# A Toeplitz matrix read back from DRAM: four heads interleaved in two transfers instead of one transfer per head

### Which function is being tuned?

```python
K = 2.0 * jnp.einsum('hn,hnl->hl', Ct, jnp.exp(P)).real      # [32 heads, 512]
y = jnp.fft.irfft(jnp.fft.rfft(u, n=2*L) * jnp.fft.rfft(K, n=2*L)[None], n=2*L)[..., :L]
y = (y + u * D[:, None]) * mask[:, None, :]
h = jax.nn.silu(y @ w1.T) * (y @ w3.T)                       # 512 -> 1792, twice
x = x + h @ w2.T
...
```

### Which lines change?

The kernel in DRAM is laid out with the head as the innermost index, so one row of 4 heads by 256 channels is 4 KB in one piece. The read is two transfers, of channels 0 to 255 and 256 to 511 of all heads. `t_raw` holds what lands as it lies, [channel, head]; ACT and DVE split it in four operations of the same size as before, each for one half of the channels and a pair of heads, reading in the order of `t_raw` and writing into `t_hi` and `t_lo` by head, as these were. TensorE takes the first two lag blocks of all heads, then the last two; DVE makes all four low parts ahead of its masks. Two filler matmuls less run while the read is under way. `t_raw` and the zeros move to other places in SBUF.

```diff
-TOEPLITZ = [(h, slice(0, L)) for h in range(HPC)]
+PIECES = [slice(0, L // 2), slice(L // 2, L)]
+PAIRS = [slice(0, HPC // 2), slice(HPC // 2, HPC)]
+TOEPLITZ = [(at, pair) for at in PIECES for pair in PAIRS]
-BUSY_WRITE, BUSY_READ, BUSY_MASK = 11, 22, 8
+BUSY_WRITE, BUSY_READ, BUSY_MASK = 11, 20, 8
-    kern = nc.dram_tensor("kern", [COPIES * HPC, KROW], F32, kind="Internal").ap()
+    kern = nc.dram_tensor("kern", [COPIES, KROW * HPC], F32, kind="Internal").ap()
-        t_raw = early.enter_context(nc.sbuf_tensor("t_raw", [P, HPC, L], F32))
+        t_raw = shifted.enter_context(nc.sbuf_tensor("t_raw", [P, L, HPC], F32))
+    def head_last(t):
+        return t.rearrange("p h q -> p q h")
...
-            sp.dma_start(kern[:, P - 1:KROW].rearrange("h (a b) -> a h b", b=NB),
-                         k_f[:].rearrange("a r (h b) -> a (r h) b", b=NB)).then_inc(kern_in, 16)
+            sp.dma_start(kern[:, (P - 1) * HPC:].rearrange("r (a x) -> a r x", x=NB * HPC), k_f[:]).then_inc(kern_in, 16)
             sp.wait_ge(kern_zero, 16)
             sp.wait_ge(kern_in, 16)
-            for i, (h, at) in enumerate(TOEPLITZ):
-                sp.dma_start(t_raw[:, h, at], bass.AP(tensor=kern.tensor, offset=h * KROW + at.start,
-                                                      ap=[[COPIES, P // COPIES], [HPC * KROW + 1, COPIES], [1, at.stop - at.start]])).then_inc(in_t[i], 16)
-            for i in range(len(TOEPLITZ)):
+            for i, at in enumerate(PIECES):
+                shifted_rows = bass.AP(tensor=kern.tensor, offset=at.start * HPC,
+                                       ap=[[COPIES * HPC, P // COPIES], [(KROW + 1) * HPC, COPIES], [1, (at.stop - at.start) * HPC]])
+                sp.dma_start(t_raw[:, at].rearrange("p q h -> p (q h)"), shifted_rows).then_inc(in_t[i], 16)
+            for i in range(len(PIECES)):
                 sp.wait_ge(in_t[i], 16)
             for n in range(EARLY, RING):
                 load_slot(n)
...
-            pk = PK[0:NA, 0:HPC * NB].rearrange("a (h b) -> a h b", b=NB)
+            pk = PK[0:NA, 0:HPC * NB].rearrange("a (b h) -> a h b", h=HPC)
...
-            for h in range(HPC):
-                ...
-                for d in range(KB):
-                    lag_block(d, t_hi, a_hi4, t_high)
-                    lag_block(d, t_hi, a_lo4, t_high)
-                for d in range(KB):
-                    last = lag_block(d, t_lo, a_hi4, t_low, d == KB - 1)
-                last.then_inc(conv_done, 1)
+            for g in range(len(PAIRS)):
+                heads = range(HPC)[PAIRS[g]]
+                pe.wait_ge(t_high, g + 1)
+                for h in heads:
+                    lag_blocks(h, 0, t_hi, (a_hi4, a_lo4))
+                pe.wait_ge(t_low, g + 1)
+                for h in heads:
+                    lag_blocks(h, 0, t_lo, (a_hi4,))
+            for h in range(HPC):
+                if h % (HPC // 2) == 0:
+                    pe.wait_ge(t_low, len(PAIRS) + h // (HPC // 2) + 1)
+                lag_blocks(h, 1, t_hi, (a_hi4, a_lo4))
+                lag_blocks(h, 1, t_lo, (a_hi4,)).then_inc(conv_done, 1)
...
-                h, at = TOEPLITZ[i]
-                act.wait_ge(in_t[i], 16)
-                act.activation(t_hi[:, h, at], t_raw[:, h, at], ACT.Copy).then_inc(t_high, 1)
+                at, pair = TOEPLITZ[i]
+                act.wait_ge(in_t[i // len(PAIRS)], 16)
+                act.activation(head_last(t_hi[:, pair, at]), t_raw[:, at, pair], ACT.Copy).then_inc(t_high, 1)
...
-                dve.tensor_tensor(t_lo[:, h, at], t_raw[:, h, at], t_hi[:, h, at].bitcast(F32), ALU.subtract).then_inc(t_low, 1)
+                dve.tensor_tensor(head_last(t_lo[:, pair, at]), t_raw[:, at, pair], head_last(t_hi[:, pair, at]).bitcast(F32),
+                                  ALU.subtract).then_inc(t_low, 1)
...
-            toeplitz_low(0)
-            toeplitz_low(1)
+            for i in range(len(TOEPLITZ)):
+                toeplitz_low(i)
             after(n_mask)
             mask(0)
-            toeplitz_low(2)
             mask(1)
-            toeplitz_low(3)
```

More of the change, by code:

```diff
@@ L150, in build @@
         marg = tables.enter_context(nc.sbuf_tensor("marg", [P, HPC * NG + HPC], F32))
-        k_f = tables.enter_context(nc.sbuf_tensor("k_f", [NA, COPIES, HPC * NB], F32))
+        k_f = tables.enter_context(nc.sbuf_tensor("k_f", [NA, COPIES, NB * HPC], F32))
+        zeros = tables.enter_context(nc.sbuf_tensor("zeros", [COPIES, (P - 1) * HPC], F32))
     w_t = sb("w_t", [P, KB, L])
@@ L180, in build @@
     drow, dm, onehot = sb("drow", [1, HPC]), sb("dm", [1, HPC, NB]), sb("onehot", [1, NA])
-    zeros = sb("zeros", [COPIES * HPC, P - 1])
     len_i, len_f, cmask = sb("len_i", [P, BATCH], I32), sb("len_f", [P, BATCH]), sb("cmask", [P, KB, BATCH])
-    with ExitStack() as early:
-        t_raw = early.enter_context(nc.sbuf_tensor("t_raw", [P, HPC, L], F32))
     with ExitStack() as early:
@@ L195, in build @@
     lmask = sb("lmask", [P, RB, BATCH])
+    with ExitStack() as shifted:
+        t_raw = shifted.enter_context(nc.sbuf_tensor("t_raw", [P, L, HPC], F32))
     r_f = sb("r_f", [P, 2, RB, TOK])
@@ L220, in build @@
     in_w = [sem(f"in_w{i}") for i in range(RING)]
-    in_t = [sem(f"in_t{i}") for i in range(len(TOEPLITZ))]
+    in_t = [sem(f"in_t{i}") for i in range(len(PIECES))]
     kern_zero, kern_in, out_done = sem("kern_zero"), sem("kern_in"), sem("out_done")
@@ L303, in _ @@
             sp.wait_ge(consts_set, 1)
-            sp.dma_start(kern[:, 0:P - 1], zeros[:]).then_inc(kern_zero, 16)
+            sp.dma_start(kern[:, 0:(P - 1) * HPC], zeros[:]).then_inc(kern_zero, 16)
             sp.dma_start(len_i[:], bass.AP(tensor=length.tensor, offset=0, ap=[[0, P], [1, BATCH]])).then_inc(in_len, 16)
             sp.wait_ge(kf_ready, 1)
-            sp.dma_start(kern[:, P - 1:KROW].rearrange("h (a b) -> a h b", b=NB),
-                         k_f[:].rearrange("a r (h b) -> a (r h) b", b=NB)).then_inc(kern_in, 16)
+            sp.dma_start(kern[:, (P - 1) * HPC:].rearrange("r (a x) -> a r x", x=NB * HPC), k_f[:]).then_inc(kern_in, 16)
             sp.wait_ge(kern_zero, 16)
             sp.wait_ge(kern_in, 16)
-            for i, (h, at) in enumerate(TOEPLITZ):
-                sp.dma_start(t_raw[:, h, at], bass.AP(tensor=kern.tensor, offset=h * KROW + at.start,
-                                                      ap=[[COPIES, P // COPIES], [HPC * KROW + 1, COPIES], [1, at.stop - at.start]])).then_inc(in_t[i], 16)
-            for i in range(len(TOEPLITZ)):
+            for i, at in enumerate(PIECES):
[3 more added lines that the diff above has]
+            for i in range(len(PIECES)):
                 sp.wait_ge(in_t[i], 16)
@@ L431, in _, with lag_blocks @@
             pe.wait_ge(xr_lo, 1)
-            arrivals = {(h, at.start): i + 1 for i, (h, at) in enumerate(TOEPLITZ)}
-            for h in range(HPC):
[L434 to L440, removed]
-                for d in range(KB):
-                    lag_block(d, t_hi, a_hi4, t_high)
-                    lag_block(d, t_hi, a_lo4, t_high)
-                for d in range(KB):
-                    last = lag_block(d, t_lo, a_hi4, t_low, d == KB - 1)
-                last.then_inc(conv_done, 1)
+            def lag_blocks(h, i, blocks_of_t, inputs):
+                sums = CONV[h][:, 0:KB * BATCH].rearrange("p (k b) -> p k b", b=BATCH)
+                for d in range(i * KB // 2, (i + 1) * KB // 2):
+                    for x in inputs:
+                        last = pe.matmul(sums[:, d:KB], blocks_of_t[:, h, block(d)], x[:, 0:KB - d, h],
+                                         start=(d == 0 and x is a_hi4 and blocks_of_t is t_hi),
+                                         stop=(d == KB - 1 and blocks_of_t is t_lo), skip_group_check=True)
+                return last
+            for g in range(len(PAIRS)):
[6 more added lines that the diff above has]
+                    lag_blocks(h, 0, t_lo, (a_hi4,))
+            for h in range(HPC):
+                if h % (HPC // 2) == 0:
+                    pe.wait_ge(t_low, len(PAIRS) + h // (HPC // 2) + 1)
+                lag_blocks(h, 1, t_hi, (a_hi4, a_lo4))
+                lag_blocks(h, 1, t_lo, (a_hi4,)).then_inc(conv_done, 1)
             def gate_up(n, c, mv_hi, mv_lo, halves=None):
@@ L684, in _ @@
             high_part(BY_ACT, 0)
-            for i in range(HPC):
+            for i in range(len(TOEPLITZ)):
                 toeplitz_high(i)
```

### What does the profiler show before the change?

How to read it: one execution, slowest core, us unless ns; L and a number is a source line. 1 busy time by engine, 2 the same in 40 slices (tenths; PEclk the granted TensorE clock), 3 DMA queues, 4 the chain that set the end, 5 groups by cost and what they waited for, 6 DMA issues and landing times.

```text
span 176.7 us, 3755 instructions; the slowest of 8 cores (173.8 to 176.7 us)
## 1 busy us (share of the span) xinstructions
PE 166.4 (94%) x1261; PEld 151.2 (86%) x1262; DVE 128.0 (72%) x256; ACT 110.4 (63%) x228; POOL 5.8 (3%) x30
## 2 busy tenths in 40 slices
PE   6768998999999999999999999999999999999980
PEld 1223498999999999999999999999999999998770
DVE  3789676878999997963699966696666677104584
ACT  3549455688599999977484775516654856315172
POOL 3540000000000000000000000000000000000000
PEclk9999999999999999999999999999999999999999
DMA  2572819999965557787299999635730000000003
GB/s 27 127 301 66 213 22 278 273 314 319 361 208 182 178 184 237 267 267 271 69 313 284 269 336 344 244 98 221 265 127 0 4 0 0 0 0 2 4 0 119
DMA packets 6372, 30.00 MB, mean 170 GB/s; under 512 B 1362, under 2 KB 1618, under 8 KB 4690
## 3 DMA queue, kind: packets, MB, share of 16 engines
q1 hardware_dynamic: 5922, 27.67, 49.4%
q10 hardware_dynamic: 432, 2.10, 3.4%
HBM read 29.22 MB, written 0.54 MB: 169 GB/s over the span
## 4 chain that ended last, share of the span: by engine, by line
PE 68%; DMA 11%; DVE 8%; issue 5%; ACT 4%; SPq 1%; DVEq 0%; ACTq 0%
PE bank L395 23%; PE bank L397 23%; PE bank L396 23%; DMA w_raw<-w 5%; DMA t_raw<-kern 4%; DVE w_raw L862 2%; DVE w_low L871 1%; DMA kern<-k_f 1%; SPq L313 1%; DMA par_sb<-par 1%; ACT w_raw L620 1%; DVE exp_f L821 1%; ACT y_b L799 1%; ACT v_f L793 0%; DVE exp_mag_f L821 0%
## 5 line engine op out<-in xcount | busy, mean ns | idle before, releaser
L871 DVE TENSOR_TENSOR w_low<-w_raw,w_high 128x512 fp32r<-128x512 f32 (+3 forms) x53 | 58.4, 1115 | 12.5 <-ACT w_high L637 12.2
L637 ACT ACTIVATE w_high<-w_raw 128x512 fp32r<-128x512 f32 (+3 forms) x53 | 50.0, 967 | 5.0 <-DVE w_raw L862 3.1
L395 PE MATMUL bank<-y_hi,w_high 128*128 128x256 f32 x112 | 31.7, 283 | 0.6 <-DVE y_lo L1015 0.5
L397 PE MATMUL bank<-y_hi,w_low 128*128 128x256 f32 x112 | 31.5, 281 | 0.0
L396 PE MATMUL bank<-y_lo,w_high 128*128 128x256 f32 x112 | 31.5, 281 | 0.0
L395 PE MATMUL bank<-a_hi,w_high 128*128 128x256 f32 x104 | 29.3, 281 | 0.0
L397 PE MATMUL bank<-a_hi,w_low 128*128 128x256 f32 x104 | 29.2, 281 | 0.0
L396 PE MATMUL bank<-a_lo,w_high 128*128 128x256 f32 x104 | 29.2, 280 | 0.0
L698 ACT ACTIVATE h_hi<-act_f 128x256 fp32r<-128x256 f32 x25 | 10.3, 412 | 21.2 <-DVE act_f L1045 21.2
L395 PEld LDWEIGHTS bank<-y_hi,w_high 128*128 128x128 f32 x112 | 21.1, 189 | 1.0 <-issue 1.0
L397 PE MATMUL bank<-h_hi,w_low 128*128 128x256 f32 x78 | 21.9, 281 | 0.0
(11 more groups left out here) (176 smaller groups left out, 288.3 us busy)
## 6 DMA issues: line engine op xcount, KB each, us to landing
w_raw<-w SPq DMA_DIRECT2D x11, 1152.0 KB, 7.8
w_raw<-w SPq DMA_DIRECT2D x12, 768.0 KB, 8.6
w_raw<-w ACTq DMA_DIRECT2D x2, 768.0 KB, 10.8
t_raw<-kern SPq DMA_DIRECT2D x4, 256.0 KB, 5.5
w_raw<-wa SPq DMA_DIRECT2D x1, 1024.0 KB, 6.2
w_t<-wq SPq DMA_DIRECT2D x1, 1024.0 KB, 14.7
x_r<-x_rev ACTq DMA_DIRECT2D x1, 512.0 KB, 6.3
x_n<-x_nat SPq DMA_DIRECT2D x1, 512.0 KB, 17.0
```

The costliest lines, as they stand in the source:

```text
L395: pe.matmul(out_ap, st_hi, mv_hi, start=start, stop=False, skip_group_check=True)
L397: return pe.matmul(out_ap, st_lo, mv_hi, start=False, stop=stop, skip_group_check=True)
L637: act.activation(high(n, cols), raw(n, cols), ACT.Copy).then_inc(w_hi_done[part], 1)
L871: dve.tensor_tensor(low(n, cols), raw(n, cols), high(n, cols).bitcast(F32), ALU.subtract).then_inc(w_lo_done[part], 1)
```

### How fast was the old version?

| | before |
|---|---|
| time, median of 3 runs | 177.93 us (177.71 to 179.31) |
| the profiled execution's own time | 178.44 us |
| its span, slowest core (all cores) | 176.7 us (173.8 to 176.7) |
| PE busy | 166.4 us, 94% |
| DVE busy / ACT busy | 128.0 us, 72% / 110.4 us, 63% |
| granted TensorE clock, eight cores | 0.994 to 1.000 |
| Toeplitz transfers | 4 of 256 KB, median 5.5 us from issue to landing |

### Did it help?

The edit cost 1.6% of the run time.

The changed kernel takes 181.18 us, median of four runs (180.9 to 181.71), against 178.19 us for the kernel before (177.71 to 179.31): ratio 1.0162, 95% interval 1.0107 to 1.0218, so 2.9 us slower. The forecast was 177.4 us and its range ended at 178.7.

The account below looks back on a forecast made before the run. TensorE was taken as the limit from 28 us on, so only the gate products' start counts; Toeplitz matmuls ending 0.2 to 0.7 us earlier, less some for masks, gave 177.93 - 0.5 = 177.4 us, range 176.4 to 178.7.

Parts of the forecast that it names:

- only the start of the gate products counts: TensorE from 28 us to the end: it hardly waits, so moving the gate products' start moves the end by as much.
- The earlier weights: Weights that SyncE can issue sooner after the earlier last landing: they meet an engine that hardly waits for them.
- the second half of the read lands near 22 us: Toeplitz read: with rows twice as long, the second half lands near 22 us instead of 24.35.
- the first half of the read, 512 KB, lands at 20.0 to 20.5 us: Toeplitz read: about where the first head did, so the first matmul starts between 20.7 and 21.2 us.
- the split operations, being of the same size, keep their 0.63 and 0.69 us: ACT and DVE's eight splits ahead of the Toeplitz matmuls: the 177.4 us forecast has no term for longer ones.
- The prediction's strongest way to the other side: ACT and DVE splits writing 2 KB apart take about 1.1 us; gate products start 0.8 us later, 178.7 us in all.
- the 48 Toeplitz matmuls run almost without a wait, in 5.4 us: TensorE ahead of the gate products: 5.4 us instead of 5.65, ending at 26.1 to 26.6 us instead of 26.78.
- the later masks cost only a part of the 0.2 to 0.7 us won: DVE does all low parts first, masks overlap less with later heads: some of the gain goes, 0.5 us is taken.
- the shorter filler is no limit: TensorE's filler before the Toeplitz matmuls, two matmuls shorter: ends at 20.3 us, before the first matmul at 20.7 to 21.2.

### Why was the prediction wrong?

The change made the kernel 2.9 us slower (ratio 1.0162) for two reasons, shown apart, that add up. The first split of the Toeplitz matrix waits for 512 KB instead of 256 KB; and the eight split operations jump between heads, each next element of their output 2 KB away, which makes each of them 1.6 to 1.9 times as long. With the jumps alone taken out, so that heads and channels are not sorted, the changed kernel took 180.44 us (1.0103, interval 1.002 to 1.0186); with the read also cut into four transfers of 256 KB and each split waiting for its own, 179.09 us (1.0026, interval 0.9975 to 1.0077). By these ratios the jumps are 0.6% (1.05 us), the size of the first transfer 0.8% (1.4 us) and what is left 0.3%, not told from zero. The intervals overlap, but each part was also seen by itself: jumping splits in the kernel before cost 1.1 us (1.0064, interval 1.0033 to 1.0096), and making its first split wait for two heads lengthened the cores that kept their clock by 1.0 us. Beside them stands TensorE's clock: in the changed kernel 7 of 32 cores had a mean granted clock under 0.991, without the jumps 1 of 32. How much of both parts goes by it was not separated.

Step by step:

- That only the start of the gate products counts, as TensorE hardly waits behind it: held. From the first gate product to the end of the span it was 148.27 us before and 148.08 after. The earlier weights bought nothing, as forecast.
- That the second half of the read lands near 22 us: held; SyncE went on to the weights at 21.94 us in the mean of the cores, 23.47 before. It was just not the landing that mattered.
- That the first half of the read, 512 KB, lands at 20.0 to 20.5 us, about where the first head's 256 KB did: this step failed. The first split starts at 20.54 us in the mean of the cores, at the end of that range, but the first head's had started at 19.79, and the cores fall into two groups, 19.5 to 19.8 and 21.0 to 22.1 us. From issue of the read to the first split it was 4.85 us in the mean instead of 4.02. The range was read off one core's trace, while the time is that of the slowest of eight. On the core that was slowest after the change another 0.9 us came from a late write to DRAM (read issued at 16.67 us), which the mean over the cores does not show (15.69 us after, 15.78 before).
- That the split operations, being of the same size, keep their 0.63 and 0.69 us: this step failed as well. They took 1.17 and 1.14 us. The prediction's strongest way to the other side had named just this, at about 1.1 us each and 0.8 us of loss; the stretch from the first split to the first gate product shows 9.17 us with the jumps and 8.26 without, 0.9 us. The mechanism and its price were right and were held for unlikely. With the splits' loop turned, so that they read single values 16 bytes apart and write in order, they took 1.13 and 1.10 us and the kernel 181.62 us.
- That the 48 Toeplitz matmuls run almost without a wait, in 5.4 us: they took 5.88 us on the slowest core (23.30 to 29.18), as the low parts came late, and 5.46 us on the slowest core with the splits in order. The step was right but for the jumps.
- That the later masks cost only a part of the 0.2 to 0.7 us won: this term was too small. The tail from the end of these matmuls to the first gate product grew from 1.65 us (26.78 to 28.43) to 2.04 (29.18 to 31.22), and from 1.48 to 2.04 in the mean of the cores. This is the new order and not the jumps: with the splits in order the tail is still 2.04 us, and in the old order without waits it is 1.32. It eats what the unbroken matmuls win: with the splits in order the stretch from the first split to the first gate product is 8.30 us in the mean, against 8.10 before.
- That the shorter filler is no limit: true of its end at 19.9 to 21.2 us (the row of the kernel before ends at 15.87 + 4.91 = 20.78 us, not at the 20.87 of the prediction, and two matmuls less make its 20.3), and blind on the other side. Between it and the first Toeplitz matmul TensorE stood idle for 1.93 to 2.12 us on the late cores, and on one of them, core 3 of the profiled execution, its granted clock then fell to half and cost 1.1 us. The filler was cut, and the landing that ends its wait came later. Six more filler matmuls gave 180.69 us (runs of 180.11 to 182.59), too wide a spread to put a figure on this part.

On the jumps, the Trainium skill, "SBUF — State Buffer", section "Door 1: The DMA port swizzle", states that SBUF has lines of 16 bytes, that at least two hits per line are needed for full bandwidth, and that each access that crosses to a new line pays. The traces agree: pairs of four-byte values read together but written 2 KB apart, and single values read 16 bytes apart but written in order, took 1.10 to 1.17 us, and in order 0.62 to 0.69. The steps that ran were of 16 bytes and more, so no run shows the size of a line.

### What carries over to other kernels?

A consumer that starts work on the first piece is priced by the landing of that piece, not by the mean rate: fewer and larger transfers with longer rows brought the last byte 1.5 us earlier and the first usable one 0.75 us later, and only the latter was on the path. Cost an operation by its access order and not by its element count alone: for these fp32 splits a jump on every element, in the reads alone or in reads and writes, added 0.4 to 0.5 us to 0.6 to 0.7. Sum up the tail behind a reordered stretch as well: taking all heads to the end together won 0.2 us of the matmuls' waits and lost 0.6 in the masks (means of the cores, splits in order). And size a filler for the spread of landings over the cores, not for one core's; that a longer one pays was not shown here.

### What did the runs show of the hardware?

- A jump in the reads alone made the fp32 splits of 512 elements per partition 1.13 us on ACT and 1.10 on DVE, against 0.62 and 0.69 in order. With jumps in reads and writes (1.12 and 1.13 us in the kernel before with its elements taken from two halves of the row in turn), or pairs read together and written 2 KB apart (1.17 and 1.14), they took hardly more. Jumps in the writes alone did not run.
- The granted clock has two levels, full (2.4 GHz) and half (1.2 GHz). After waits of TensorE of 1.90 to 2.60 us, ahead of the first Toeplitz matmul or of the filler before it, the clock fell to half on some cores and not on others with the same wait: core 3 of the changed kernel fell after 1.96 us, cores 1 and 7 with 2.12 and 2.09 us did not. Where it fell, it cost 1.1 us (core 3 of the changed kernel, until 26 us) or 4.4 us (core 3 of the kernel before with its first split waiting for two heads, where it stayed at half beyond 32 us). The Trainium skill, "TensorE: Matmul & The Clock Gate", Part 1, has its activity monitor pass four or eight clock pulses of every eight, never five to seven; the traces agree, with 0.50 and 1.00, and 0.53 to 0.88 only in windows in which the clock changes.
- The first Toeplitz landing fell into two groups of cores in one execution, 4.15 to 4.54 us behind its issue on cores 0, 2, 4 and 6, and 5.23 to 5.42 on cores 1, 3, 5 and 7. In the run with splits in order it was 4.18 to 4.29 us on cores 0, 3 and 6 and 4.87 to 5.55 on the others, so the late cores are not always the same. What decides it was not tried.
